# A decoder layer on eight cores: fillers in the scan, and the own half's keys projected head by head

### What does this kernel compute?

```python
x = x + mamba(layernorm(x))                  # scan over 512 tokens, 256 channels, 16 states
x = x + cross(self_attn(layernorm(x)), ctx)  # 16 heads of 8; causal, then over 154 context tokens
x = x + moe(layernorm(x))                    # best of 8 experts, 128 -> 512 -> 128

def mha(xq, xk, xv, causal):
    q = einsum('bsd,hde->bhse', xq, Wq) + bq      # k and v likewise
    scores = einsum('bhqe,bhke->bhqk', q, k) / sqrt(8)
    w = softmax(where(mask, scores, min) if causal else scores)
    return einsum('bhqk,bhke->bhqe', w, v) @ Wo + bo
```

### What does the change do?

Ten fillers are issued after the drive in the iteration of pair 0 of the second half. The projection of the first half's keys is issued ahead of the sums of pair 5 instead of behind them, and the first of its three parts is stacked from ScalarE's queue. GpSimd orders the columns of the key weights by head (`wk1_heads`), a small matmul orders the bias, and the own keys come out with the eight rows of a head together. Heads 0 to 3 are picked as before, from 32 rows. For the other twelve GpSimd copies the three parts of four heads under each other (96 rows), and one pick matmul a head takes them. Units are picked in iterations 0, 1, 2, 3, 5, 6 instead of 0 to 5, with one filler behind each.

```diff
+        UNITS_AT = {0: 2, 1: 3, 2: 4, 3: 5, 5: 6, 6: 7}
...
-            for j in range(PARTS):
+            for j in range(1, PARTS):
                 stack(sp, "k0", j, k_stack[:, :, 0:CH])
...
+            def restack(g):
+                if g == 1:
+                    pool.wait_ge(k0_split.sem, k0_split.at(2))
+                for j in range(PARTS):
+                    if j:
+                        pool.wait_ge(split.sem, split.at(("k1", j)))
+                    else:
+                        pool.wait_ge(part0.sem, part0.at("k1"))
+                    restacked.by(pool.tensor_copy(restacked_k[32 * j:32 * j + 32, g - 1, :], parts["k1"][32 * g:32 * g + 32, j, :]), (g, j))
+                    pool.wait_ge(restacked.sem, restacked.given)
...
+                if s == (1, 2):
+                    settle()
+                    by_heads = lambda ap: ap.rearrange("p (e h) -> p h e", h=H)
+                    heads_sb.by(pool.tensor_copy(to_heads[:, :].rearrange("p (h e) -> p h e", h=H), by_heads(ident[:, :])), "ident")
+                    pool.wait_ge(mats_in, 16)
+                    heads_sb.by(pool.tensor_copy(wk1_heads[:, :].rearrange("p (h e) -> p h e", h=H), by_heads(mat("wk1"))), "wk1")
...
             first_key_parts()
+            for g in range(1, G):
+                restack(g)
             context_parts()
...
+                    k0_sb.by(nc.scalar.copy(bk1_heads[:, :], ps[:, 7, 0:1]), "bias")
+            stack(act, "k0", 0, k_stack[:, :, 0:CH])
             a_rstd_of(1)
...
             for k in range(H + SUM_LAG):
-                if 2 <= k + 2 < H // 2:
-                    to_stack("q", k + 2)
-                    to_stack("k1", k + 2)
+                if k in UNITS_AT:
+                    to_stack("q", UNITS_AT[k])
+                    to_stack("k1", UNITS_AT[k])
...
             def project_kv(c):
                 pe.wait_ge(axnt.sem, axnt.at(c))
+                if c == 0:
+                    pe.wait_ge(heads_sb.sem, heads_sb.at("wk1"))
+                    pe.wait_ge(cols_in, 16)
+                    mm(ps[:, 7, 0:1], to_heads[:, :], col("bk1"), start=True, stop=True)
...
-                proj_ps.by(mm(ps[:, 7, 256:512], mat("wk1"), axnT[:, chunk(c)], start=True, stop=True), f"k{c}")
+                w_k = wk1_heads[:, :] if c else mat("wk1")
+                proj_ps.by(mm(ps[:, 7, 256:512], w_k, axnT[:, chunk(c)], start=True, stop=True), f"k{c}")
...
                 if s == (1, 5):
                     spread_c(*order[-1])
+                    project_kv(0)
...
                 if s == (1, 0):
+                    keep_busy(10, 7)
                     continue
...
-                if s == (1, 5):
-                    project_kv(0)
...
-                if s == "k1":
+                if s == "k1" and u >= GH // 2:
+                    g = 2 * u // GH
+                    pe.wait_ge(restacked.sem, restacked.at((g, PARTS - 1)))
+                    for n, h in enumerate(heads):
+                        last = mm(ps[0:96, bank, chunk(n)], pick_r[:, h % GH, :], restacked_k[:, g - 1, :], start=True, stop=True)
+                elif s == "k1":
...
                             last = mm(ps[0:96, bank, chunk(n)], pick_k[:, h, at:at + 96],
-                                      parts[s][:, j, :], start=(j == 0), stop=(j == PARTS - 1))
+                                      parts[s][0:32, j, :], start=(j == 0), stop=(j == PARTS - 1))
...
                     max_self(k)
-                    if 2 <= k + 2 < H // 2:
-                        pick("q", k + 2)
-                        pick("k1", k + 2)
+                    if k in UNITS_AT:
+                        pick("q", UNITS_AT[k])
+                        pick("k1", UNITS_AT[k])
+                        keep_busy(1, 7)
                     elif k < EXP_LAG:
                         keep_busy(2, 7)
```

More of the change, by code:

```diff
@@ L182, in decoder_kernel @@
         rest = {"k0": spa[:, 1, :]}
+        to_heads = sb("to_heads", [P, D])
+        wk1_heads = sb("wk1_heads", [P, D])
+        bk1_heads = sb("bk1_heads", [P, 1])
         pick_q = sb("pick_q", [P, H, 32], BF16)
@@ L210, in decoder_kernel @@
         late_tiles = late[:, :, :].rearrange("p k (t d) -> p k t d", t=CT)
-        pick_k = late[:, :, :].rearrange("p k c -> p (k c)").bitcast(BF16)[:, 0:H * PICK_W].rearrange("p (h m) -> p h m", h=H)
+        late_bf = late[:, :, :].rearrange("p k c -> p (k c)").bitcast(BF16)
+        pick_k = late_bf[0:32, 0:GH * PICK_W].rearrange("p (m c) -> p m c", m=GH)
+        pick_r = late_bf[0:96, GH * PICK_W:GH * (PICK_W + 96)].rearrange("p (m c) -> p m c", m=GH)
+        restacked_k = late_bf[0:96, GH * (PICK_W + 96):GH * (PICK_W + 96) + (G - 1) * NQ].rearrange("p (g t) -> p g t", g=G - 1)
         x2, fxn, acc = (late_tiles[:, k, :, :] for k in range(3))
@@ L268, in decoder_kernel @@
                      ["pad_col", "pad_row", "pick0", "pick_q"])
-        pick_k_sb = sig("pick_k_sb", ["zero", "ones"])
+        pick_k_sb = sig("pick_k_sb", ["zero", "ones"] + [f"r{j}" for j in range(PARTS)])
+        restacked = sig("restacked", [(g, j) for g in range(1, G) for j in range(PARTS)])
         dconst = sig("dconst", ["busy", "eps", "halo", "cut", "identb", "ones_k", "taps", "a_neg", "dp0", "dp1"])
@@ L320, in decoder_kernel @@
         low_rows = sig("low_rows", ["k"])
-        k0_sb = sig("k0_sb", ["k0"])
+        k0_sb = sig("k0_sb", ["k0", "bias"])
+        heads_sb = sig("heads_sb", ["ident", "wk1"])
         k0_split = sig("k0_split", ["rest", 1, 2])
@@ L499, in picks_k @@
                 settle()
-                pick_k_sb.by(pool.memset(pick_k.rearrange("p h m -> p (h m)").bitcast(FP32), 0.0), "zero")
+                pick_k_sb.by(pool.memset(late_bf[0:96, 0:GH * (PICK_W + 96)].bitcast(FP32), 0.0), "zero")
                 pool.wait_ge(pick_k_sb.sem, pick_k_sb.at("zero"))
-                pick_k_sb.by(pool.tensor_copy(pick_k[:, :, (PARTS - 1) * HD:PICK_W].rearrange("p h (j m) -> p h j m", m=32)[:, :, :, 0:HD],
-                                              by_head.unsqueeze(2).to_broadcast([P, H, PARTS, HD])), "ones")
+                of_head = lambda j: ident[32 * j:32 * j + 32, 32 * j:32 * j + 32].rearrange("p (m e) -> p m e", e=HD)
+                pick_k_sb.by(pool.tensor_copy(pick_k[:, :, (PARTS - 1) * HD:PICK_W].rearrange("p m (j c) -> p m j c", c=32)[:, :, :, 0:HD],
+                                              of_head(0).unsqueeze(2).to_broadcast([32, GH, PARTS, HD])), "ones")
+                pool.wait_ge(pick_k_sb.sem, pick_k_sb.given)
+                for j in range(PARTS):
+                    pick_k_sb.by(pool.tensor_copy(pick_r[32 * j:32 * j + 32, :, :].rearrange("p m (j c) -> p m j c", c=32)[:, :, :, HD * j:HD * j + HD],
+                                                  of_head(j).unsqueeze(2).to_broadcast([32, GH, PARTS, HD])), f"r{j}")
+                    pool.wait_ge(pick_k_sb.sem, pick_k_sb.given)
+            def restack(g):
+                if g == 1:
+                    pool.wait_ge(k0_split.sem, k0_split.at(2))
+                for j in range(PARTS):
+                    if j:
[4 more added lines that the diff above has]
+                    pool.wait_ge(restacked.sem, restacked.given)
             def scale_turned(c, p):
@@ L718, in first_part @@
                 act.wait_ge(proj_ps.sem, proj_ps.at(s))
-                part0.by(nc.scalar.activation(parts[s][:, 0, :], where, ACT.Identity, bias=col(bias)), s)
+                part0.by(nc.scalar.activation(parts[s][:, 0, :], where, ACT.Identity, bias=bias), s)
             def axnt_copy(c):
@@ L767, in _ @@
                 if s == (1, 5):
-                    first_part("k0", ps[:, 7, 256:512], "bk1")
+                    first_part("k0", ps[:, 7, 256:512], col("bk1"))
                     act.wait_ge(dt1_sb.sem, dt1_sb.at("dt"))
                     k0_sb.by(nc.scalar.activation(rest["k0"][:, :], ps[:, 7, 256:512], ACT.Identity, bias=col("bk1")), "k0")
+                    k0_sb.by(nc.scalar.copy(bk1_heads[:, :], ps[:, 7, 0:1]), "bias")
+            stack(act, "k0", 0, k_stack[:, :, 0:CH])
             a_rstd_of(1)
@@ L775, in _ @@
             act.wait_ge(pad_in, 16)
-            first_part("q", ps[:, 0, 0:NQ], "bq1")
-            first_part("k1", ps[:, 7, 256:512], "bk1")
+            first_part("q", ps[:, 0, 0:NQ], col("bq1"))
+            act.wait_ge(k0_sb.sem, k0_sb.at("bias"))
+            first_part("k1", ps[:, 7, 256:512], bk1_heads[:, 0:1])
             act.wait_ge(proj_ps.sem, proj_ps.at("v2"))
-            first_part("k2", ps[:, 1, 0:SK], "bk2")
+            first_part("k2", ps[:, 1, 0:SK], col("bk2"))
             ctx_sb.by(nc.scalar.activation(k2_all, ps[:, 1, 0:SK], ACT.Identity, bias=col("bk2")), "k2")
@@ L833, in _ @@
             h_sb.by(nc.scalar.activation(hT[:, :], ps[:, 2, 0:NQ], ACT.Identity, bias=col("bo1")), "h")
-            first_part("q2", ps[:, 0, 0:NQ], "bq2")
+            first_part("q2", ps[:, 0, 0:NQ], col("bq2"))
             for u in range(H // 2):
@@ L976, in split_rest @@
```

(22 more changed lines are left out.)

### What did one profiled run look like?

One profiled execution on the slowest core, in us unless ns is written; L12 is line 12 of the kernel. 1 busy time (PEld: TensorE's weight loads), 2 busy tenths in 40 slices (PEclk: granted clock), 3 DMA queues, 4 the chain that ended last, 5 costly groups with the idle time before them and its releaser, 6 DMA issues.

```text
span 207.0 us, 3418 instructions; the slowest of 8 cores (202.9 to 207.0 us)
## 1 busy us (share of the span) xinstructions
PE 181.6 (88%) x1223; PEld 113.7 (55%) x1232; DVE 124.6 (60%) x236; ACT 117.1 (57%) x252; POOL 54.0 (26%) x94
## 2 busy tenths in 40 slices
PE   7899886796949869997998999988899879999994
PEld 2545664464626644555664555433444456799994
DVE  3696499999999599445779881112791234121212
ACT  3478899999667040135784757713616632545360
POOL 6394557994726363305000000000000000000000
PEclk9999999999995999999999999999999999999999
DMA  3940996000000000266200000000000000000000
GB/s 77 199 141 2 294 291 234 0 0 0 3 0 0 0 0 3 35 55 53 46 0 2 3 1 1 3 0 0 3 2 2 3 0 0 3 0 0 0 5 25
DMA packets 5289, 7.71 MB, mean 37 GB/s; under 512 B 2239, under 2 KB 4889, under 8 KB 4889
## 3 DMA queue, kind: packets, MB, share of 16 engines
q1 hardware_dynamic: 5273, 7.49, 15.4%
HBM read 6.36 MB, written 0.13 MB: 31 GB/s over the span
## 4 chain that ended last, share of the span: by engine, by line
PE 52%; DVE 16%; issue 6%; ACT 3%; POOL 1%; DVEq 0%; POOLq 0%; ACTq 0%
PE ps L1636 7%; PE ps L1629 7%; PE ps L1289 5%; PE ps L1166 4%; DVE negm L1059 3%; DVE wy L953 3%; PE ps L1479 3%; PE ps L1411 3%; PE ps L1437 2%; PE ps L1487 2%; PE ps L1467 2%; PE ps L1256 2%; DVE hs L933 2%; PE ps L1424 1%; DVE negm L1104 1%
## 5 line engine op out<-in xcount | busy, mean ns | idle before, releaser
L933 DVE TENSOR_TENSOR_SCAN hs<-dA,ps 128x1024 f32<-128x1024 f32 x16 | 36.4, 2277 | 2.9 <-PE ps L1256 2.9
L701 ACT ACTIVATE dA<-dts,a_neg 128x255 f32<-128x255 f32 x64 | 27.1, 496 | 4.8 <-DVE hs L933 4.3
L1166 PE MATMUL ps<-busy 128*128 128x512 bf16 x98 | 27.9, 408 | 1.8 <-DVE dA L880 1.2
L1289 PE MATMUL ps<-wy,ident 128*128 128x512 f32 x42 | 22.1, 637 | 0.0
L1059 DVE TENSOR_REDUCE negm<-ps 128x1 f32<-128x384 f32 (+1 forms) x32 | 18.6, 619 | 5.2 <-PE ps L1438 4.9
L862 ACT ACTIVATE wy<-ps,cols 128x256 f32<-128x256 f32 x32 | 13.0, 468 | 13.1 <-PE ps L1636 11.4
L953 DVE TENSOR_TENSOR wy<-hs,ps 128x1024 f32<-128x1024 f32 x16 | 19.2, 1206 | 0.0
L820 ACT ACTIVATE hs<-ps 128x896 f32<-128x896 f32 x16 | 14.6, 915 | 7.0 <-PE ps L1467 6.9
L1256 PE MATMUL ps<-ident,hs 128*128 128x128 f32 x128 | 17.7, 282 | 0.5 <-POOL hs L511 0.5
L511 POOL TENSOR_TENSOR hs<-uT,bt 128x512 f32<-128x512 f32 x16 | 16.5, 1039 | 5.4 <-DVE uT L1024 4.7
L1166 PEld LDWEIGHTS ps<-busy 128*128 128x128 bf16 x107 | 10.4, 102 | 11.9 <-issue 3.9
(11 more groups left out here) (238 smaller groups left out, 303.0 us busy)
## 6 DMA issues: line engine op xcount, KB each, us to landing
w<-in_w SPq DMA_DIRECT2D x2, 2048.0 KB
mats<-in_mats SPq DMA_DIRECT2D x1, 1028.0 KB, 8.3
k_stack<-parts_k SPq DMA_DIRECT2D x9, 64.0 KB
k_stack<-parts_k SPq DMA_DIRECT2D x9, 38.5 KB
x_tok<-in_x SPq DMA_DIRECT2D x2, 128.0 KB, 3.1
w_in<-in_w_in SPq DMA_DIRECT2D x2, 128.0 KB, 3.3
rows<-in_rows SPq DMA_DIRECT2D x1, 196.0 KB, 8.3
out_x<-late SPq DMA_DIRECT2D x2, 64.0 KB, 1.6
```

The costliest lines, as they stand in the source:

```text
L701: last = nc.scalar.activation(dA[:, order.index((c, p)) % DA_RING, d, n, 1:CH], dts[:, c, d, 1:CH], ACT.Exp, scale=a_neg[:, d, 2 * p + n:2 ...
L933: scanned.by(nc.vector.tensor_tensor_scan(states, dA[:, k % DA_RING, :, :, :].rearrange("p d n t -> p (d n t)"), driven, 0.0, ALU.mult, AL ...
L1166: mm(ps[:, bank, :], busy[:, 0:P], busy[:, :], start=True, stop=True)
L1289: last = mm(two(ps[:, 5, :]), ident[:, :], wy[:, order.index((c, p)) % W_RING, :, n, :], start=(p == 0 and n == 0), stop=(p == PAIRS - 1 a ...
```

### How fast was the old version?

| what | value |
|---|---|
| median of 3 runs | 207.69 us (207.68 to 208.83) |
| the profiled execution's own time | 209.15 us |
| its span, slowest core (0) | 207.0 us |
| spans of the eight cores | 202.9 to 207.0 us |
| granted TensorE clock, core 0, mean over the span | 0.984 |
| granted TensorE clock, core 0, 60 to 62, 62 to 68, 68 to 70 us | 0.83, 0.50, 0.96 |
| PE, DVE, ACT, POOL busy | 88%, 60%, 57%, 26% |
| chain that ended last: PE, DVE, issue, ACT | 52%, 16%, 6%, 3% |

### What did the forecast say?

Two critical-chain stretches were touched: the scan's second half, slowed by half clock, and the picks, where TensorE is full. 207.7 - 4.0 (clock) + 0.3 (bias) - 1.8 (picks) = 202.2 us, range 200.3 to 205.3.

### What happened to the run time?

Faster: a run takes 1.4% less time than it did.

| | before | after |
|---|---|---|
| median of 14 executions each, same chips | 208.43 us | 205.50 us (204.47 to 207.08) |
| ratio, 95% interval | | 0.9861 [0.9827, 0.9894] |
| profiled execution: own time, slowest span | 209.15, 207.0 us | 207.08, 204.9 us |
| slowest core's span, median | 205.75 us (20 executions beside the experiments) | 203.3 us (14) |
| cores with a mean clock below 0.9945 | 124 of 160 | 20 of 112 |

What follows compares the result with a forecast made beforehand.

Steps and rivals of the forecast that it cites:

- the clock of the scan: State scan, second half: ten fillers take 2.2 of TensorE's 2.89 us wait for VectorE, so the half-level clock should go.
- 4.0 us for that drop: Scan's second half: without the clock drop the slowest core comes near core 3, which ended 4.1 us earlier; 4 us less.
- 1.8 us for the picks: Picks: two pick matmuls replace six, freeing 0.5 us; filler takes 0.22 back; VectorE becomes limit, scores begin 1.8 us earlier.
- the drop goes on all cores, so that the slowest comes near the undisturbed one: Scan's second half: no core's clock drops any more, and the slowest comes near core 3; 4 us less.
- the wait for the first half's keys is mostly inside the 4 us: Ahead of first self-attention scores: earlier projection and second DMA queue remove most of core 0's 1.2 us, mostly counted already.
- the bias matmul, 0.3 us: The added matmul for the bias costs 0.3 us of the critical chain.
- GpSimd's copies of the regrouped keys: Ahead of the picks: nine GpSimd copies, about 0.4 us each, should end before their picks.

### Why was the prediction too low?

The forecast was 202.2 us, 5.5 us less than before; 205.50 us was measured, 2.9 us less than 208.43 in the same series. The direction was right, and so was the main cause; the two large terms were mis-sized, and the step that all cores would keep their clock failed, since a new drop came elsewhere.

- **Main cause: the clock of the scan.** Before, TensorE waited 2.89 us for VectorE at 62 us, and on six of eight cores its clock fell to 1.2 GHz, until 64 to 68 us. On core 0 four sum matmuls then took 3.62 us, against 1.88 us at full clock. (The forecast set 1.72 us beside the 3.62; that is their share of the chain, where those at half clock have 3.41 us. No term of the sum used it.) Ten fillers in that wait stop this: added alone to the kernel before they cut the time from 207.91 to 206.14 us (ratio 0.9920), and cores with a mean clock below 0.9945 fell from 124 of 160 to 2 of 48; the whole change without the ten took 207.02 us (ratio 0.9971). The Trainium skill, "TensorE: Matmul & The Clock Gate", Part 1, says that "the default state is throttled, and activity releases the throttle"; the trace agrees, with 0.50 behind the wait and 1.00 with the fillers in it.
- **Failed step, mis-sized: 4.0 us for that drop.** The figure was the difference of two cores of one profiled execution, 207.0 and 202.9 us. That execution took 209.15 us itself, yet the 4.0 us were taken from 207.69 us, the median of others. The undisturbed core's 202.9 us and 2.15 us, about what the device time has beyond the span, make 205.1 us, so from 207.69 us only 2.6 us could go this way; the fillers alone gave 1.8.
- **Failed step, mis-sized: 1.8 us for the picks.** VectorE was to become the limit of an iteration, at 1.16 us. By the forecast's own figures it could not: TensorE's 1.61 us less 0.5 for the picks and plus 0.22 for the filler are 1.33 us. The iteration went from 1.61 to 1.40 us, with TensorE busy throughout (3.00 of 3.00 us from 95 to 98 us on core 0); the scores began 1.15 us earlier, and between the first and the last maxima 0.9 us was gained. Without the filler behind the picks undisturbed cores gain another 0.65 us, with waits for ScalarE's copies and VectorE's maxima then in the chain's way, but the clock drops last longer and the whole takes 207.24 us.
- **Failed step: the drop goes on all cores, so that the slowest comes near the undisturbed one.** The drop of the scan went, and another came. The first four heads' picks now contract 32 rows in place of 128, with the same columns and count. Behind them the clock falls to 1.2 GHz at 95 us on some cores, which end up to 3.0 us later (204.9 against 201.9 us). With the same picks on 128 rows, 1 of 80 cores ends at or above 203.0 us, with the whole change 25 of 160, and on one chip the times were 204.49 and 205.67 us.
- **Held, but not through the clock: the wait for the first half's keys is mostly inside the 4 us.** On the dropped core before, TensorE waited 1.22 us for these keys ahead of its first maximum, on the undisturbed one 0.27 us. The fillers do not take this off: with them alone, cores at full clock still wait 0.14 to 1.74 us there, and the slowest ends at 204.2 us. The earlier projection and the second queue do: with the whole change it is 0.14 us in the chain of core 0, and that matmul waits 0.28 us on all cores. No run parted the two measures.
- **Mis-sized: the bias matmul, 0.3 us.** It takes 0.12 us of the chain, and the first maximum starts at 93.88 us, 0.08 us earlier than on the undisturbed core before.
- **Right:** GpSimd's copies of the regrouped keys, 0.39 to 0.46 us each, made no pick wait on undisturbed cores.

The balance in slowest spans: the forecast's 202.2 us stands for a span of 200.05 us, and 203.3 was measured. Of the 3.25 us between them, 1.46 is 209.15 less 207.69, the two starting points that were mixed; 0.9 the picks; 0.9 the new drop (203.3 to 202.4 with 128 rows). That these three fill the gap is partly luck: the 0.3 us for the bias was too much, while the slowest core without the new drop ends behind the median undisturbed one (202.35 against 201.9 us in the second run with 128 rows), and the two nearly cancel.

### What carries over to other kernels?

A drop seen on one core of one profiled execution is priced against that execution's own time, and a time that is set by the slowest of eight cores gains only down to the next core that is late for another reason. Before an engine is called the new limit, its time is set beside what the change leaves to the old one: here 1.16 against 1.33 us. Whoever narrows matmuls to fewer rows to save work should look at the granted clock behind them, on all cores; here six fillers behind them cost undisturbed cores 0.65 us, and the time without them was still longer, 207.24 against 205.50 us in two series. When two variants differ by a drop that comes on one core in six, spans and clocks of all cores tell them apart sooner than the times do.

### What did the hardware show unexpectedly?

In the whole change without the scan's fillers, the same wait of 2.89 us in the same execution lowered the clock on core 1 and not on core 0. Twelve pick matmuls of 32 rows and 256 columns, 1.48 us in all, were followed by a lowered clock on the four profiled cores of the whole change that ended at or above 203.0 us, and with it about one core in six ends that late; over 128 rows they took 1.48 us too, and it did not come in either profiled execution. Why one core falls and its neighbour does not, these runs do not show. One trace of it they hold: in the two profiled executions of the whole change, the four cores that fell at 95 us had first reached full clock 5.78 to 5.98 us into their span, and of the twelve others one had (5.96 us).
